# First chunk of a mixture-of-experts kernel: steps 1 to 7 as seven products of blocks, two of their weight sums by accumulating DMAs

**Profiler page.** One profiled execution on the slowest core, in us unless ns is written; L12 is line 12 of the kernel. 1 busy time (PEld: TensorE's weight loads), 2 busy tenths in 40 slices (PEclk: granted clock), 3 DMA queues, 4 the chain that ended last, 5 costly groups with the idle time before them and its releaser, 6 DMA issues.

```text
span 1671.0 us, 18914 instructions
## 1 busy us (share of the span) xinstructions
PE 1645.8 (98%) x7288; PEld 1364.2 (82%) x7288; DVE 1170.5 (70%) x1579; ACT 708.7 (42%) x820; POOL 1005.6 (60%) x276
## 2 busy tenths in 40 slices
PE   7999999998999999999999999999999999999999
PEld 6888888877888888888888887888888888888887
DVE  5777757795766777966667796766677968667551
ACT  3322222242655556545555554555555423222220
POOL 5444444456888888788888888888888512010000
PEclk9999999998999999999999999999999999999999
DMA  6565655566556855376676556658856696433320
GB/s 217 194 247 192 247 215 202 201 251 242 186 199 240 294 199 200 123 298 207 231 273 222 191 193 238 212 181 276 300 183 199 168 241 156 113 89 101 101 63 2
DMA packets 112826, 329.62 MB, mean 197 GB/s; under 512 B 9184, under 2 KB 76896, under 8 KB 77152
## 3 DMA queue, kind: packets, MB, share of 16 engines
q1 hardware_dynamic: 112736, 328.40, 58.4%
HBM read 261.23 MB, written 67.14 MB: 197 GB/s over the span
## 4 chain that ended last, share of the span: by engine, by line
PE 74%; DVE 4%; issue 2%; DMA 1%; ACT 0%; DVEq 0%
PE bank_b L607 13%; PE bank_b L609 13%; PE bank_b L611 13%; PE bank_e L607 7%; PE bank_e L609 7%; PE bank_e L611 7%; PE bank_a L607 4%; PE bank_a L609 4%; PE bank_a L611 4%; DVE gated L846 2%; DMA blocks<-gated 1%; DVE left_low L792 0%; PE bank_b L666 0%; PE bank_b L668 0%; DVE raw L798 0%
## 5 line engine op out<-in xcount | busy, mean ns | idle before, releaser
L436 POOL TENSOR_TENSOR right_low<-raw,right_high 128x2048 fp32r<-128x2048 f32 (+1 forms) x261 | 983.7, 3792 | 486.1 <-ACT right_high L453 485.7
L607 PE MATMUL bank_b<-right_high,left_high 128*128 128x512 f32 x1280 | 498.3, 389 | 0.0
L611 PE MATMUL bank_b<-right_high,left_low 128*128 128x512 f32 x1280 | 498.0, 389 | 0.0
L609 PE MATMUL bank_b<-right_low,left_high 128*128 128x512 f32 x1280 | 497.9, 389 | 0.0
L453 ACT ACTIVATE right_high<-raw 128x2048 fp32r<-128x2048 f32 (+1 forms) x261 | 402.0, 1563 | 147.3 <-DMA raw<-we 99.0
L611 PEld LDWEIGHTS bank_b<-right_high,left_low 128*128 128x128 f32 x1280 | 240.3, 188 | 50.0
L607 PEld LDWEIGHTS bank_b<-right_high,left_high 128*128 128x128 f32 x1280 | 240.3, 188 | 50.0
L609 PEld LDWEIGHTS bank_b<-right_low,left_high 128*128 128x128 f32 x1280 | 240.4, 188 | 49.6
L607 PE MATMUL bank_e<-right_high,left_high 128*128 128x512 f32 x640 | 249.1, 389 | 0.0
L609 PE MATMUL bank_e<-right_low,left_high 128*128 128x512 f32 x640 | 249.0, 389 | 0.0
L611 PE MATMUL bank_e<-right_high,left_low 128*128 128x512 f32 x640 | 249.0, 389 | 0.0
(11 more groups left out here) (55 smaller groups left out, 1163.0 us busy)
## 6 DMA issues: line engine op xcount, KB each, us to landing
raw<-we SPq DMA_DIRECT2D x103, 1024.0 KB, 5.5
raw<-spare SPq DMA_DIRECT2D x96, 1024.0 KB, 4.8
blocks<-gated SPq DMA_DIRECT2D x32, 1024.0 KB, 9.3
x_raw<-blocks SPq DMA_DIRECT2D x256, 128.0 KB, 2.9
spare<-raw SPq DMA_DIRECT2D x24, 1024.0 KB, 9.1
spare<-x_raw SPq DMA_DIRECT2D x8, 1024.0 KB, 8.5
raw<-wt SPq DMA_DIRECT2D x32, 256.0 KB, 5.9
x_raw<-x SPq DMA_DIRECT2D x6, 1024.0 KB, 9.4
```

The lines of the kernel that those rows point to most:

```text
L436: nc.gpsimd.tensor_tensor(right_low[b][:, k, :], raw[slot(m)][:, k, :], right_high[b][:, k, :].bitcast(F32), ALU.subtract).then_inc(low_ma ...
L607: nc.tensor.matmul(bank[:, :], lhs_high[:, k, :], right_high[b][:, k, :], start=opens and k == 0, stop=False, skip_group_check=not opens)
L609: nc.tensor.matmul(bank[:, :], lhs_high[:, k, :], right_low[b][:, k, :], start=False, stop=False, skip_group_check=not opens)
L611: last = nc.tensor.matmul(bank[:, :], lhs_low[:, k, :], right_high[b][:, k, :], start=False, stop=k == KQ - 1, skip_group_check=not opens)
```

**Timings so far.**

| what | value |
|---|---|
| time, median of 3 | 1672.12 us |
| the profiled execution: its time, its span | 1672.83 us, 1671.0 us |
| PE busy | 1645.8 us (98%), 7288 matmuls |
| VectorE (DVE) busy | 1170.5 us (70%) |
| ScalarE (ACT) busy | 708.7 us (42%) |
| GpSimd (POOL) busy | 1005.6 us (60%) |
| DMA, mean over the span | 197 GB/s |

**Computes.**

```python
# x 2048 x 1024, We 8 x 1024 x 1024, Wg 4 x 8 x 1024, Wt1 4 x 512 x 1024, Wt2 4 x 512, all float32
expert_out = relu(einsum('bd,ehd->bhe', x, We))
gate = softmax(einsum('bd,ted->bet', x, Wg), axis=1)
gated = einsum('bhe,bet->bht', expert_out, gate)
h1 = relu(einsum('bht,tkh->bkt', gated, Wt1))
out = einsum('bkt,tk->bt', h1, Wt2)
```

**Patch.** Only step 0 of chunk 0 stays classical. Steps 1 to 7 run the seven products, so x's sums S1 to S4 are needed for chunk 0 as well and are made right after its loads (`made` is `x_raw[0]`, `more` is `x_raw[1]`). The weight sums of these steps are used at once and stored as before. T1 is made by ScalarE writing -W11 and a DMA from GpSimd's queue accumulating W12 from DRAM; T2 by ScalarE writing -W22 and a DMA accumulating T1 from SBUF; T3 = W11 + T2 and T4 = W21 + T2 by VectorE in place (S2 and T2 have their signs turned). In steps 1 to 6 VectorE instead of GpSimd makes the low part of W22. The seven raw slots are the four of `raw` and the three of `x_raw`.

```diff
+        slots = [*raw, x_raw[2], x_raw[0], x_raw[1]]
+PLACE = {W21: OF_W21, T4: OF_W21, T1: OF_W12, W22: OF_W22, T2: OF_T2}
+PLACE_OF_W11 = (OF_W11, OF_X0, OF_X1, OF_W11, OF_X1, OF_W11, OF_X1, OF_W11)
-            order[S] = (C11, C21, C12, C22) if S < STEPS else (C11, C22, C12, C21)
+            order[S] = (C11, C21, C12, C22) if S < 1 else (C11, C22, C12, C21)
...
+            def add_up(S, j):
+                if j == T1:
+                    pool.wait_ge(w11_negated, S)
+                    at = S % PAIRS * 2 * HALVES + S // PAIRS + HALVES
+                    upon, term_in = PLACE[T1], we_rows[at * P:(at + 1) * P, 0:KQ * N]
+                if j == T2:
+                    pool.wait_ge(w22_negated, S)
+                    wait_sum(pool, S, T1)
+                    upon, term_in = PLACE[T2], flat(PLACE[T1])
+                pool.dma_start(flat(upon), term_in, accum_op=ALU.add).then_inc(sum_in[j], 16)
+
+            for m in range(FIRST):
+                right_lows(m)
+            for j in (S1, S2, S4):
+                left_lows(0, j)
+            add_up(1, T1)
+            right_lows(operand(1, W11))
+            add_up(1, T2)
+            right_lows(operand(1, W21))
+            left_lows(0, S3)
+            for S in range(1, STEPS):
+                right_lows(operand(S, T1))
+                right_lows(operand(S, T2))
+                right_lows(operand(S, T3))
+                if S + 1 < STEPS:
+                    add_up(S + 1, T1)
+                else:
+                    right_lows(operand(S, W22))
+                right_lows(operand(S, T4))
+                right_lows(operand(S + 1, W11))
+                if S + 1 < STEPS:
+                    add_up(S + 1, T2)
+                right_lows(operand(S + 1, W21))
...
+            def w11_negative(S):
+                act.wait_ge(raw_in[PLACE_OF_W11[S]], came[operand(S, W11)])
+                act.wait_ge(spare_out[T1], spared(S - 1))
...
+                nc.scalar.activation(slots[PLACE[T1]][:, :, :], slots[PLACE_OF_W11[S]][:, :, :], ACT.Copy, scale=-1.0
+                                     ).then_inc(w11_negated, 1)
...
+            def first_step():
+                for j in (S1, S2, S4):
+                    left_highs(0, j)
+                gate_exp(0)
+                for k in order[0]:
                     if k == C12:
...
+                        right_highs(operand(1, W11))
+                        w11_negative(1)
+                        w22_negative(1)
+                        right_highs(operand(1, W21))
+                        left_highs(0, S3)
+                        right_highs(operand(1, T1))
                     for h in range(2):
...
                         relu_of(first_banks[k][h])
...
+                    if negatives:
+                        w11_negative(S + 1)
                     right_highs(at + 1)
...
                     right_highs(at + 3)
+                    if negatives:
+                        w22_negative(S + 1)
...
                 for h in range(2):
-                    if s == 1:
+                    if S == 1:
+                        wait_seen(pe, 0, C22, h)
+                    elif s == 1:
                         pe.wait_ge(shifted_made, c + 1)
...
+            def sum_on_t2(S, j):
+                of, at = (W11, PLACE_OF_W11[S]) if j == T3 else (W21, PLACE[W21])
+                wait_low(dve, operand(S, of))
+                if j == T3:
+                    dve.wait_ge(w11_negated, S)
+                wait_sum(dve, S, T2)
+                nc.vector.tensor_tensor(slots[at][:, :, :], slots[at][:, :, :], slots[PLACE[T2]][:, :, :], ALU.add
+                                        ).then_inc(sum_made[j], 1)
+
+            def w22_lows(S):
+                m = operand(S, W22)
+                dve.wait_ge(high_made, high(m, 0))
+                nc.vector.tensor_tensor(right_low[m % RING][:, :, :], slots[slot(m)][:, :, :],
+                                        right_high[m % RING][:, :, :].bitcast(F32), ALU.subtract).then_inc(low_by_dve, 1)
...
             for j in LOW_BY_DVE[0]:
                 left_lows(0, j)
+            for j in SUMS:
+                x_sum(0, j)
```

More of the change, by code:

```diff
@@ L26 @@
 PRODUCTS = 7
-A11, A12, S1, S2, S3, S4, A22 = range(7)
-A21 = S3
+A11, A12, S1, S2, S3, S4, A22, A21 = range(8)
+SUMS = (S1, S2, S3, S4)
 W11, W21, T1, T2, T3, W22, T4 = range(7)
@@ L113, in mmoe_kernel @@
         tower_banks = [*bank_b[0], *bank_a, *bank_e, *bank_b[1]]
-        raw_in = [sem(f"raw_in{b}") for b in range(RING)]
+        raw_in = [sem(f"raw_in{b}") for b in range(7)]
         half_in = sem("half_in")
@@ L128, in mmoe_kernel @@
         spare_made = sem("spare_made")
-        spare_out = [sem(f"spare_out{b}") for b in range(5)]
+        spare_out = {j: sem(f"spare_out{n}") for j, n in SPARE.items()}
+        sum_in = {j: sem(f"sum_in{SPARE[j]}") for j in (T1, T2)}
+        sum_made = {j: sem(f"sum_made{SPARE[j]}") for j in (T3, T4)}
+        w11_negated = sem("w11_negated")
+        w22_negated = sem("w22_negated")
         left_high_made = sem("left_high_made")
@@ L134, in mmoe_kernel @@
         low_made = sem("low_made")
+        low_by_dve = sem("low_by_dve")
         parts_done = sem("parts_done")
@@ L225, in step, with sums @@
         def step(S, h):
-            return (S - STEPS) * 2 + h + 1
+            return (S - 1) * 2 + h + 1
+        def sums(c, j):
+            return c * len(SUMS) + SUMS.index(j) + 1
         def headed(g):
@@ L328, in _ @@
             load_x0(0, 0)
-            first_load(0, OF_W11)
+            first_load(OF_W11)
             load_x0(0, 1)
             load_x0(1, 0)
-            first_load(0, OF_W21)
+            first_load(OF_W21)
             load_x0(1, 1)
-            first_load(0, OF_W12)
+            first_load(OF_W12)
             sp.dma_start(wg_raw, wg).then_inc(wg_in, 16)
-            first_load(0, OF_W22)
-            for s in range(STEPS):
+            first_load(OF_W22)
+            spare_to_dram(0, T1)
+            spare_to_dram(0, T2)
+            wait_left_low(sp, 0, S2)
+            sp.wait_ge(sums_made, sums(0, S4))
+            load(operand(1, W11))
+            wait_low(sp, OF_W22)
+            load(operand(1, W22))
+            spare_to_dram(0, T3)
+            spare_to_dram(0, T4)
+            free(0, T4)
+            wait_low(sp, OF_W21)
+            load(operand(1, W21))
+            for s in range(1, STEPS):
+                last = s == STEPS - 1
+                spare_to_dram(s, T1)
+                if s == 1:
+                    wait_left_low(sp, 0, S3)
+                elif s == 2:
+                    wait_low(sp, OF_W11)
+                    free(0, T3)
+                elif not last:
+                    free(s - 1, T3)
+                if not last:
+                    load(operand(s + 1, W11))
+                else:
+                    free(s - 1, T3)
+                    load_x(1, 1)
                 last_tiles(s - 1, 0)
                 last_tiles(s - 1, 1)
[L340 to L346, removed]
                 spare_to_dram(s, T2)
@@ L351, in _ @@
                 spare_to_dram(s, T4)
[L352 to L358, removed]
-                if s == 1:
-                    load_x(1, 0)
-                    load_x(1, 1)
-            for m in range(FIRST + RING, FIRST + 2 * RING):
+                if s == 2:
+                    free(1, T3)
+                    load_x(1, 0)
+                if last:
+                    wait_sum(sp, s, T2)
+                    free(s, T1)
+                    load(LOOP)
+                wait_low(sp, operand(s, W22))
+                load(operand(s + 1, W22) if not last else LOOP + 1)
+                if last:
+                    free(s, T3)
+                    load(LOOP + 2)
+                free(s, T4)
+                load(operand(s + 1, W21) if not last else LOOP + 3)
+            for m in range(LOOP + RING, LOOP + 2 * RING):
                 load_after(m)
@@ L402, in x_blocks, with left_of @@
         def x_blocks(c):
-            first, second, made = (gated[:, q, :, :] if c == 0 else x_raw[q][:, :, :] for q in range(3))
             upper, lower = slice(0, HALF_ROWS), slice(HALF_ROWS, ROWS)
-            return {A11: first[:, :, upper], S3: first[:, :, lower], A12: second[:, :, upper], S4: second[:, :, upper],
-                    A22: second[:, :, lower], S1: made[:, :, upper], S2: made[:, :, lower]}
+            first, second = (gated[:, q, :, :] if c == 0 else x_raw[q][:, :, :] for q in range(2))
+            of_x = {A11: first[:, :, upper], A21: first[:, :, lower], A12: second[:, :, upper], A22: second[:, :, lower]}
+            if c == 0:
+                made, more = x_raw[0][:, :, :], x_raw[1][:, :, :]
+                return {**of_x, S1: made[:, :, upper], S2: made[:, :, lower], S4: more[:, :, upper],
+                        S3: more[:, :, lower]}
+            made = x_raw[2][:, :, :]
+            return {**of_x, S1: made[:, :, upper], S2: made[:, :, lower], S4: of_x[A12], S3: of_x[A21]}
+        def left_of(j):
```

(43 more changed lines are left out.)

270 lines of the change are left out of this document (146 added, 124 removed).

**Forecast.** TensorE was taken to bound the kernel where the change acts. From 1672.1 us, 37.7 and 5 us were subtracted and 11, 4, 2 and 1 us added, giving 1647 us, range 1633 to 1662 us.

**Outcome.** Slower: a run takes 0.51% more time than it did.

The changed kernel took 1679.02 us (median of 5 runs, 1677.44 to 1680.83) against 1670.98 us before: a ratio of 1.0051, 95% interval 1.0036 to 1.0065. It is slower by some 8 us, though TensorE does 168 matmuls fewer. The profiled execution spans 1677.2 us (before 1671.0), and TensorE is busy for 1616.0 us (96%) instead of 1645.8 us (98%): 30 us less work, 36 us more waiting.

A forecast was written before the change was run, and what follows sets the result against it.

The forecast's parts named there:

- Less work on TensorE, 37.7 us: Steps 1 to 7 of chunk 0: 24 matmuls fewer each, 168 x 0.2246 us, 37.7 us less on the path.
- Later steps have 15 to 20 us of slack ... I count 1 us: Steps after step 1: each sum has slack, VectorE, ScalarE and GpSimd keep room in 38 us; 1 us more.
- Accumulating DMAs of about 9 us: Making T1 and T2: each transfer takes 5.5 to 9.1 us, judged by its nearest plain kin.
- the way to a slower kernel: Seven steps: 20 us accumulating DMAs form a 48 us chain, 5 us more each, about 1710 us; chance of slower 0.08.
- Gates in step 0, 2 us: Step 0 of chunk 0: the x sums put off the gates, 2 us more.
- Opening of step 1, 11 us and 4 us of lowered clock: Step 0 to 1: TensorE stalls 11 us for C22's weighing, relus behind first T1; lowered clock 4 us more.
- Passage to chunk 1, 5 us back: Chunk 0 to chunk 1: sums and splits come earlier, about 5 of the passage's 8.8 us come back.

The follow-up runs named there:

- The reorderings: Changed kernel with queue orders alone changed: W22's negation behind C22's relus, 1679.74 us; several orders, 1685.48 us; T4 behind C11's additions, 1687.38 us.

**Why the prediction was wrong.**

**Main cause.** The kernel became 8 us slower (6 us between the two profiled executions, from which the parts are read), since 38.1 us less of matmuls were outweighed by 49.0 us of new waits and of lowered clock behind them: 18.9 us in steps 1 to 6, 11.7 us in step 0, 9.9 us in step 7 and 8.5 us at the opening of step 1; 4.3 us came back in step 8. The largest of these comes from a loop that holds no matmul: VectorE's work on one step, the load of the next W22, ScalarE's negation of it and a relu take 41.3 us a round on average, against 38.08 us of matmuls, so this loop and not TensorE sets the pace of steps 2 to 6. With three quarters of the two in-place sums T3 and T4 left out a round took 40.0 us, and the kernel 1667.5 us instead of 1679.0 us. A second share of the same cause is that VectorE's sums of two SBUF tiles wait for GpSimd: with three quarters of GpSimd's low parts left out (in step 7 a half) a round took 40.0 us too, and the kernel 1665.9 us.

Step by step:

- **Less work on TensorE, 37.7 us: right.** Seven steps of 192 matmuls became steps of 168; with steps of 43.52 us in the trace before that is 38.1 us, and where the sums were cut down, steps without a wait did take 38.08 us.
- **"Later steps have 15 to 20 us of slack ... I count 1 us": the step that failed.** It was booked at 1 us, and steps 1 to 6 lost 18.9 us and step 7 9.9 us. The slack was taken from when each sum is needed, one sum at a time, and the room from the shares of busy time: VectorE is busy for some 33 us of 41. But its order is fixed. Of the 42.2 us of the round of step 2, 31.4 us are VectorE's in the loop, and the other 10.8 us are a load that can start only after VectorE has made the low part of W22, and ScalarE's negation ahead of the relu that VectorE needs. Idle time inside such a loop is no room.
- **Accumulating DMAs of about 9 us: nearly right in size.** They landed in 8.4 and 12.0 us, not in the 20 us that were named as the way to a slower kernel. With plain copies in their place (no addition) they took 5.4 and 9.4 us, and the kernel 1665.0 us; a round of the loop took 39.7 us instead of 41.3 us, and W22's load, which comes right behind T1's accumulation, 5.5 us instead of 7.2 us. So they are a part of the loss, but not by the chain from T1 over T2 to T3.
- **Gates in step 0, 2 us: mis-sized, 11.7 us.** The x sums took 3.4 us each beside GpSimd's splits, against 1.23 us with GpSimd idle, and the four of them put off T1 by 7.9 us and the gates by 9.5 us; TensorE waited 9.0 us, and its clock was at the lower level for a part of the rest. The trace before had shown such a price: T1 and T2 of its step 0 took 4.47 and 4.29 us beside GpSimd, T3 and T4 2.29 us without it. Where the gates were moved ahead of T2 in VectorE's order, step 0 ended at 61 us again, but step 1 opened 4.9 us later than in the changed kernel and the whole took 1684.7 us.
- **Opening of step 1, 11 us and 4 us of lowered clock: the mechanism was right, the size 8.5 us.** With the first T1's split behind the relus of step 0 in ScalarE's order it fell to 2.8 us. The clock cost less: after the wait ten matmuls ran 0.43 us apart (the clock at its lower level, 1.2 GHz) instead of 0.227 us, some 2 us, which stand in the account of step 1. The 5.2 us won there did not last: the next sum T3 started 4.65 us earlier, ran for 9.99 us beside GpSimd instead of 6.43 us, and ended 1.1 us earlier.
- **Passage to chunk 1, 5 us back: it came (4.3 us), but its price did not stand in the sum.** The first x sums and low parts that VectorE does in step 7 took 17 us (8.1 and 8.9 us), TensorE waited 5.7 us for an addition behind them, and step 7 was 9.9 us longer than its matmuls. With GpSimd's low parts of step 7 cut to a half and those of the steps before to a quarter, step 7 was 6.1 us shorter.

The loop and this contention meet. The Trainium skill says in "SBUF — State Buffer", section "Who interferes with whom", that a VectorE instruction with two inputs in SBUF contends with a GpSimd instruction that reads SBUF, and calls the shared port pair "an exclusive lock": the second one to start waits until the first is done. The traces agree. In the changed kernel the T3 of step 1 began at 83.71 us, while GpSimd split from 83.14 to 87.99 us, and ended 2.15 us after that, close to its own 2.28 us; where GpSimd had little to do, no T3 or T4 behind step 1 took more than 2.29 us. One case goes beyond that rule: with the first T1's split moved, T3 began at 79.06 us and ended at 89.05 us, 2.16 us after GpSimd's second split in a row (82.02 to 86.89 us), though this split began after T3. Why T3 did not get its turn between the two stays open.

What was shown is that VectorE's two sums and GpSimd's low parts are on the path, each by a run that left part of that work out. That the W22 load closes the loop was read from the timelines: ScalarE waits for it in all five rounds, and with plain copies the round became 1.6 us shorter and the load 1.7 us. The reorderings, which should have opened the loop, moved the wait (to the relu of C12, behind the negation and two splits) or brought VectorE's sums beside GpSimd's work (10.75 us for two), and none made the kernel faster by more than its runs scatter. How much of the 13 us that the kernel with fewer low parts gained is contention alone stays open, and so does the question of an order in which this change would pay.

**What to carry to other kernels.**

Before a saving on the engine that bounds the kernel is booked, add up the round of each other engine from one step to the same point of the next, with the loads and the queue positions in it, and compare it with the new, shorter step; a share of busy time below one proves no room. Where a part of the loop is cut and a few steps run without a wait, look on until a lead is used up: three steps took 38.08 us here, and the next one 42.0 us. Price VectorE's operations on two SBUF tiles at what they take beside GpSimd (here 3.4 us instead of 1.2 us, and up to 10 us instead of 2.3 us), not at what they take where GpSimd is idle; the trace before can show both, as it did here in step 0 (4.47 us beside GpSimd, 2.29 us behind it). And moving a wait in one in-order queue is worth little where the next entry waits for the same load: look at what stands behind it first.

**What the runs showed of the hardware.**

- One in-place sum of 128x2048 f32 in SBUF took 2.28 us alone, 6.4 us at most in the changed kernel and 9.99 us with the first T1's split moved. There two GpSimd instructions back to back blocked it for both (77.46 to 86.89 us), with no turn in between. Where a sum began during the last of GpSimd's splits, it ended 2.1 to 2.2 us behind that split's end (in the trace before at 35.15 us, the split at 33.01 us; in the changed kernel at 90.14 us, the split at 87.99 us).
- A 1 MB DMA from GpSimd's queue took 8.4 us from DRAM with accumulation and 5.4 us without it, and from SBUF to SBUF 12.0 us with and 9.4 us without it. Its issue took 0.89 us on GpSimd with accumulation and 0.57 us without it.
